# Ranking edges by bin with three counts in one fp32 word, and table entries of 16 bits loaded in pairs

## The diff under test

The 49 bins become 51, in three sets of 17. An edge's one-hot is made for its bin's number within the set, 17 one-hots in all; it is weighted by 1, 256 or 65536 according to the set, so that one fp32 scan counts three bins in the three bytes of a word. The scan runs in three lots (6, 6 and 5 one-hots), TensorE sums the picked words in fp32, and VectorE cuts out each edge's byte. The start of a bin is written as two bf16 halves that lie in one 32-bit word; ScalarE picks that word, 51 times in all, into 17 buffers in place of 7, and TensorE adds the halves as 480 bf16 columns into three banks, one for each set, from which VectorE selects by predicated copies. In the last three rankings these additions are spread over 14 groups of tiles in place of 7, and the ranking starts 14 groups ahead of the end of its chunk. The two tables of offsets hold 16-bit entries that are loaded two in a word and split with a mask and a shift in registers; VectorE loads 2 words for every group, where it loaded 8 for every two groups, and TensorE 4 words for every two groups, where it loaded 4 for each.

```diff
-BG = 7
+
+
+DG = 3
+GB = -(-NB // DG)
+NBP = DG * GB
+LOTS = [(0, 6), (6, 12), (12, 17)]
+GP = max(b - a for a, b in LOTS)
+PB = GB
 CHUNKS = [240] * 5
-assert sum(CHUNKS) == EC and NB % BG == 0
+assert sum(CHUNKS) == EC and max(CHUNKS) < 256 and LOTS[-1][1] == GB
...
+SPREAD = 14
...
-LW = 8
+LW = 2
...
-        oh = view(CMAX * NB // 2, [NB * CMAX], BF16)
+        oh = view(CMAX * GB // 2, [GB * CMAX], BF16)
+        word, upper1, upper2, weight = (view(CMAX // 2, [CMAX], BF16) for _ in range(4))
+        unit = view(CMAX, [CMAX], F32)
+        byte = view(CMAX, [CMAX], I32)
...
         cnt_at = top[0]
-        seen = view(CMAX * NB // 2, [NB * CMAX], F16, at=cnt_at)
-        picked = view(BG * CMAX, [BG, CMAX], F32, at=cnt_at + CMAX * NB // 2)
+        seen = view(2 * GP * CMAX, [2, GP * CMAX], F32, at=cnt_at)
+        ohw = view(CMAX * GP // 2, [GP * CMAX], BF16, at=cnt_at + 2 * GP * CMAX)
+        pick_at = cnt_at + 2 * GP * CMAX + GP * CMAX // 2
+        picked = view(PB * CMAX, [PB, CMAX], F32, at=pick_at)
+        picked_b = view(PB * CMAX, [PB, 2 * CMAX], BF16, at=pick_at)
         oht = view(PR * PW * CAPMAX // 2, [PR, PW, CAPMAX], BF16)
...
-        tab = sb("tab", [1, TPAD], I32)
-        tab_s = sb("tab_s", [1, TPAD], I32)
+        tab = sb("tab", [1, TPAD], U16)
+        tab_s = sb("tab_s", [1, TPAD], U16)
...
+        tab_w, tab_sw = (v[0:1, :].bitcast(I32) for v in (tab, tab_s))
...
+        ps_count, ps_base = ps_rank[1][:, 2 * NBP:2 * NBP + CMAX], [ps_rank[0], ps_idx, ps_val]
...
-            rounds = min(TG[k] // W // TURN, CHUNKS[k + 1] // PW // MIX) if k + 1 < K else TG[k] // W // TURN
+            more = units[k + 1] if k + 1 < K else 0
+            rounds = min(QUADS[k] // TURN, more // MIX) if more else QUADS[k] // TURN
 
...
-            if k + 1 < K:
-                for u in range(rounds * MIX, CHUNKS[k + 1] // PW):
+            if more == rounds * MIX > 0:
+                finish(k + 1)
+            first = QUADS[k] - SPREAD
+            for q in range(rounds * TURN, QUADS[k]):
+                if k + 2 < K and q >= first:
+                    if q == first:
+                        rank_first(k + 2)
+                    for g in range(NBP * (q - first) // SPREAD, NBP * (q - first + 1) // SPREAD):
+                        rank_group(k + 2, g)
+                apply_turn(k, 0, q)
+                u = rounds * MIX + q - rounds * TURN
+                if u < more:
                     perm_turn(k + 1, 0, u)
-                finish(k + 1)
-            groups = NB // BG
-            for q in range(rounds * TURN, QUADS[k]):
-                if k + 2 < K and q >= QUADS[k] - groups:
-                    if q == QUADS[k] - groups:
-                        rank_first(k + 2)
-                    rank_group(k + 2, q - QUADS[k] + groups)
-                apply_turn(k, 0, q)
+                    if u == more - 1:
+                        finish(k + 1)
             if k + 2 < K:
                 rank_rest(k + 2)
 
...
+        def entries(eng, words, most):
+
+            return [nc.s_assert_within(e, 0, most, skip_runtime_bounds_check_because="the tables are "
+                                       "computed from counts of bins and places, which have these bounds")
+                    for w in words for r in [eng.snap(w)] for e in (r & 0xFFFF, r >> 16)]
...
+                dve.tensor_scalar(upper1[e, 0:c], t0[e, 0:c], float(GB), None, ALU.is_ge)
+                link(dve.tensor_scalar(upper2[e, 0:c], t0[e, 0:c], float(2 * GB), None, ALU.is_ge))
+                dve.tensor_scalar(weight[e, 0:c], upper1[e, 0:c], 255.0, 1.0, ALU.mult, ALU.add)
+                dve.tensor_scalar(unit[e, 0:c], upper1[e, 0:c], 1.0 / 256 - 1.0, 1.0, ALU.mult, ALU.add)
+                link(dve.scalar_tensor_tensor(out=word[e, 0:c], in0=upper1[e, 0:c], scalar=float(-GB),
+                                              in1=binb[e, 0:c], op0=ALU.mult, op1=ALU.add))
+                dve.scalar_tensor_tensor(out=weight[e, 0:c], in0=upper2[e, 0:c], scalar=65536.0 - 256.0,
+                                         in1=weight[e, 0:c], op0=ALU.mult, op1=ALU.add)
+                dve.scalar_tensor_tensor(out=unit[e, 0:c], in0=upper2[e, 0:c], scalar=1.0 / 65536 - 1.0 / 256,
+                                         in1=unit[e, 0:c], op0=ALU.mult, op1=ALU.add)
+                link(dve.scalar_tensor_tensor(out=word[e, 0:c], in0=upper2[e, 0:c], scalar=float(-GB),
+                                              in1=word[e, 0:c], op0=ALU.mult, op1=ALU.add))
+                dve.tensor_scalar(byte[e, 0:c], weight[e, 0:c], 255.0, None, ALU.mult)
...
             def rank_first(k):
                 c, e = CHUNKS[k], slice(0, EP)
-                oh2, seen2 = (v[e, 0:NB * c].rearrange("p (b c) -> p b c", c=c) for v in (oh, seen))
+                oh2 = oh[e, 0:GB * c].rearrange("p (b c) -> p b c", c=c)
                 prep(k)
-                for b in range(NB):
-                    ins = dve.tensor_scalar(oh2[:, b, :], binb[e, 0:c], iota_r[e, b:b + 1], None, ALU.is_equal)
+                for g in range(GB):
+                    ins = dve.tensor_scalar(oh2[:, g, :], word[e, 0:c], float(g), None, ALU.is_equal)
                 ins.then_inc(s_oh, 1)
                 dve.wait_ge(s_oh, k + 1)
 
-                link(dve.tensor_tensor_scan(seen[e, 0:NB * c], ones_f[e, 0:1].to_broadcast([EP, NB * c]),
-                                            oh[e, 0:NB * c], 0.0, ALU.mult, ALU.add))
-                link(dve.tensor_copy(upto[e, :].unsqueeze(2), seen2[:, :, c - 1:c]))
-                dve.tensor_copy(hist[e, 0:1], upto[e, 0:1])
-                link(dve.tensor_tensor(hist[e, 1:NB], upto[e, 1:NB], upto[e, 0:NB - 1], ALU.subtract))
+                for i, (a, b) in enumerate(LOTS):
+                    w = (b - a) * c
+                    mine = seen[e, i % 2, 0:w]
+                    ohw2, mine2 = (v.rearrange("p (b c) -> p b c", c=c) for v in (ohw[e, 0:w], mine))
+                    link(dve.tensor_tensor(ohw2, oh2[:, a:b, :],
+                                           weight[e, 0:c].unsqueeze(1).to_broadcast([EP, b - a, c]), ALU.mult))
+                    if i > 1:
+                        dve.wait_ge(s_count, k * len(LOTS) + i - 1)
+                    link(dve.tensor_tensor_scan(mine, ones_f[e, 0:1].to_broadcast([EP, w]), ohw[e, 0:w], 0.0,
+                                                ALU.mult, ALU.add))
+                    link(dve.tensor_copy(tiles_f[e, a:b].unsqueeze(2), mine2[:, :, c - 1:c]))
+                    dve.tensor_tensor(mine, mine, oh[e, a * c:b * c], ALU.mult).then_inc(s_pick, 1)
+
+                link(dve.tensor_copy(tiles_i[e, 0:GB], tiles_f[e, 0:GB]))
+                dve.tensor_scalar(base_i[e, 0:GB], tiles_i[e, 0:GB], 255, None, ALU.bitwise_and)
+                dve.tensor_scalar(base_i[e, GB:2 * GB], tiles_i[e, 0:GB], 8, 255, ALU.arith_shift_right,
+                                  ALU.bitwise_and)
+                link(dve.tensor_scalar(base_i[e, 2 * GB:NBP], tiles_i[e, 0:GB], 16, None, ALU.arith_shift_right))
+                link(dve.tensor_copy(upto[e, :], base_i[e, :]))
+
+                link(dve.tensor_copy(hist[e, :], upto[e, :]))
+                hist3, upto3 = (v[e, :].rearrange("p (r g) -> p r g", g=GB) for v in (hist, upto))
+                for a, b in LOTS:
+                    ins = dve.tensor_tensor(hist3[:, :, a + 1:b], upto3[:, :, a + 1:b], upto3[:, :, a:b - 1], ALU.subtract)
+                link(ins)
                 dve.sem_inc(s_hist, 1)
 
                 link(dve.tensor_tensor(upto[e, :], hist[e, :], upto[e, :], ALU.subtract))
-
-                def pick(g):
-                    at = slice(g * BG * c, (g + 1) * BG * c)
-                    dve.tensor_tensor(seen[e, at], seen[e, at], oh[e, at], ALU.mult).then_inc(s_pick, 1)
-                for g in range(2):
-                    pick(g)
                 dve.wait_ge(s_cum, k + 1)
 
-                link(dve.tensor_copy(tiles_f[:], ps_rank[1][:, 0:NB]))
-                link(dve.tensor_tensor_scan(tiles_inc[:], ones_f[:, 0:NB], tiles_f[:], 0.0, ALU.mult, ALU.add))
+                link(dve.tensor_copy(tiles_f[:], ps_rank[1][:, 0:NBP]))
+                link(dve.tensor_tensor_scan(tiles_inc[:], ones_f[:, 0:NBP], tiles_f[:], 0.0, ALU.mult, ALU.add))
                 link(dve.scalar_tensor_tensor(out=base[:], in0=tiles_inc[:], scalar=-1.0, in1=tiles_f[:],
                                               op0=ALU.add, op1=ALU.subtract))
-                link(dve.tensor_tensor(base[e, :], base[e, :], ps_rank[1][e, NB:2 * NB], ALU.add))
-                link(dve.tensor_tensor(base[e, :], base[e, :], upto[e, :], ALU.add))
-                dve.sem_inc(s_base, 1)
-                for g in range(2, NB // BG):
-                    pick(g)
+                link(dve.tensor_tensor(base[e, :], base[e, :], ps_rank[1][e, NBP:2 * NBP], ALU.add))
+                link(dve.tensor_tensor(base_i[e, :], base[e, :], upto[e, :], ALU.add))
```

(146 more changed lines are left out.)

## What the kernel has to compute

```python
for _ in range(2):
    h = segment_sum(adj_val[:, None] * h[adj_col], adj_row, num_segments=N)   # h: 12501 x 128, fp32
    acc = acc + h
graph_item_embs = acc / 3
...   # sessions of 50 places: gathers, tanh and sigmoid layers, a weighted sum sess_emb
scores = 12.0 * l2norm(sess_emb) @ l2norm(graph_item_embs).T                   # 1024 x 12501
```

## The kernel as it stood

| what | before |
|---|---|
| median of 3 runs | 4347.57 us |
| the profiled execution's own time | 4343.28 us |
| its span in the trace | 4341.5 us |
| TensorE matmul busy | 3111.5 us (72%) |
| VectorE busy | 3371.9 us (78%) |
| ScalarE busy | 1532.6 us (35%) |
| GpSimd busy | 2825.0 us (65%) |
| chain that ended last, largest engines | GpSimd 33%, VectorE 22%, issue 19%, TensorE 14% |

### One profiled run, no edit

The page is one execution under the profiler, slowest core; times in us unless marked ns, Lnnn a source line. Parts: engine busy times, 40 slices in busy tenths (PEclk is TensorE's granted clock), DMA queues, the critical chain, the costliest instruction groups (busy, mean ns, idle before and its releaser), DMA issues.

```text
span 4341.5 us, 84098 instructions
## 1 busy us (share of the span) xinstructions
PE 3111.5 (72%) x20541; PEld 2682.7 (62%) x20542; DVE 3371.9 (78%) x10606; ACT 1532.6 (35%) x4535; POOL 2825.0 (65%) x2771
## 2 busy tenths in 40 slices
PE   5959957994898499765566666656655654688888
PEld 4949957884888489765455555555555553454444
DVE  7979998999899899976777777777666666465665
ACT  5939915980795199200000000000000003454543
POOL 0067666667666757677677777777777776776640
PEclk9979988997999799998778888888888887898999
DMA  0011111111111111141431111111111114489983
GB/s 10 0 30 48 44 41 35 43 40 40 40 42 44 35 38 44 46 118 53 117 94 52 53 52 53 53 53 53 52 53 53 53 52 95 52 118 121 132 130 146
DMA packets 150575, 263.21 MB, mean 61 GB/s; under 512 B 48655, under 2 KB 101182, under 8 KB 145182
## 3 DMA queue, kind: packets, MB, share of 16 engines
q0 software_dynamic: 88000, 180.40, 21.1%
q1 hardware_dynamic: 7074, 51.86, 2.9%
q10 hardware_dynamic: 55228, 27.70, 2.3%
HBM read 195.73 MB, written 64.05 MB: 60 GB/s over the span
## 4 chain that ended last, share of the span: by engine, by line
POOL 33%; DVE 22%; issue 19%; PE 14%; DMA 6%; DVEq 3%; POOLq 1%; ACT 1%; ACTq 0%; SPq 0%
POOL arena L521 29%; DVE arena L749 6%; DMA scores<-arena 4%; POOL arena L537 4%; PE ps_app L1086 3%; PE ps_val L1048 3%; DVE arena L587 3%; DVE arena L717 3%; DVE arena L672 3%; PE ps_rank L1022 2%; PE ps_idx L1045 2%; DVE arena L679 2%; DMA arena<-combined_rows,idx 1%; PE ps_app L1130 1%; DVE arena L583 1%
## 5 line engine op out<-in xcount | busy, mean ns | idle before, releaser
L1086 PE MATMUL ps_app<-arena 128*128 x11520 | 1660.5, 305 | 821.5 <-SPq L442 375.0
L1086 PEld LDWEIGHTS ps_app<-arena 128*128 128x128 f32 x11520 | 1549.9, 216 | 928.6 <-issue 925.8
L521 POOL DMA_INDIRECT arena<-in_emb,arena x1175 | 1292.7, 1100 | 805.9 <-issue 346.3
L749 DVE TENSOR_TENSOR arena<-arena,ps_app 128x256 f32 x2880 | 1190.2, 413 | 486.7 <-PE ps_app L1086 465.7
L521 POOL DMA_INDIRECT arena<-h_rows,arena x1175 | 1134.6, 966 | 376.1 <-issue 374.9
L717 DVE TENSOR_SCALAR arena<-iota_r,arena 128x256 f32<-128x256 f32 x2880 | 1197.8, 417 | 119.0 <-issue 108.5
L1233 ACT ACTIVATE arena<-arena 125x128 bf16<-125x128 bf16 x3360 | 1061.9, 569 | 132.8 <-DVE arena L670 132.5
L1288 ACT ACTIVATE arena<-arena 128x128 f32 x70 | 20.6, 295 | 1870.1 <-ACTq L1281 1868.7
L1048 PE MATMUL ps_val<-arena 125*128 125x288 bf16 x3600 | 642.1, 287 | 0.0
L537 POOL DMA_INDIRECT arena<-combined_rows,idx x400 | 388.4, 971 | 190.4 <-issue 116.1
L1045 PE MATMUL ps_idx<-arena 125*128 125x288 bf16 x2400 | 495.9, 288 | 19.6 <-ACT arena L1233 19.4
(11 more groups left out here) (196 smaller groups left out, 2290.7 us busy)
## 6 DMA issues: line engine op xcount, KB each, us to landing
scores<-arena SPq DMA_DIRECT2D x32, 1280.0 KB, 22.6
arena<-in_emb,arena POOLq DMA_INDIRECT x1175, 2.5
arena<-h_rows,arena POOLq DMA_INDIRECT x1175, 2.5
scores<-arena SPq DMA_DIRECT2D x8, 1130.5 KB, 18.6
arena<-combined_rows,idx POOLq DMA_INDIRECT x400, 13.4
h_rows<-arena ACTq DMA_DIRECT2D x7, 896.0 KB
combined_rows<-arena ACTq DMA_DIRECT2D x7, 896.0 KB, 5.0
arena<-in_emb ACTq DMA_DIRECT2D x6, 896.0 KB
```

The costliest lines, as they stand in the source:

```text
L521: pool.indirect_dma_start(out=gath[:, at:at + D], out_offset=None, in_=table[:, :], in_offset=bass.IndirectOffsetOnAxis(ap=idx_s[:, TG0[k] ...
L749: ins = dve.tensor_tensor(part, part, ps_app[n][:, u, :], ALU.add)
L1086: ins = pe.matmul(ps_app[b][:, u, r * P:r * P + P], hot[:, b, u, r * P:r * P + P], gath[:, bass.ds(offs[u], D)], start=True, stop=True)
```

## Expected

VectorE was taken to set the first layer's pace, the gathers only from the last chunk's indices on. Rankings save 2 x 13 + 3 x (14 - 2 + 10) = 92 us, loads cost 10: 4266 us, range 4232 to 4308.

## On the chip

The kernel now needs 1.2% less time.

The changed kernel takes 4292.5 us (median; 4286.5 to 4296.1) against 4345.9 us in the same comparison: 0.9877 of the time before, with a 95% interval of 0.9859 to 0.9894, so 53 us or 1.2% faster.

What follows compares the result with a forecast made beforehand.

Steps and rivals of the forecast that it cites:

- The sum for the ranking: Five first-layer rankings: 2 x 13 + 3 x (14 - 2 + 10) = 92 us saved.
- the first two rankings: First two rankings: VectorE waits 17 us for base additions; permutation starts about 13 us earlier each time.
- the other three: Last three rankings: each saves 14 - 2 + 10 us, from VectorE's steps, bank reads and base additions.
- VectorE's part of a later ranking: VectorE's ranking steps up to the tables: saves some 14 us in each of the other three rankings.
- the prediction's own terms: VectorE, per ranking: one-hots 10 to 3.5 us, scan 24.7 to 8.6, picks to about 4.4; weighting 2.5, extra steps 7 added.
- The reads from three banks: VectorE, per later ranking: three reads of the bank in place of one give back 2 us.
- the spread and cheaper additions of the bins' starts: Last three rankings, TensorE: seven additions per four tiles (2.9 us) become 3.6 cheaper ones over 14 groups; 10 us each.
- What reaches the end: Gathers cannot start before the last chunk's indices, so time the five rankings lose ahead of them should reach the end.
- the term for the loads: VectorE loads bins once per group, not once per two, and splits words in registers: 10 us charged.
- The discount for fewer words: VectorE's loads of bins: waits on issue are 0.3 us each, but smaller loads may wait less.
- The strongest case on the other side: Loads and splits cost 0.4 us in each of 264 groups, 106 us, giving 4362 us; slower 0.04.

Runs made afterwards that it cites:

- run 40: No run number, 40 is microseconds: the timed run of the packed tables alone on the kernel before, 4383.8 us, 1.0091 of before, 40 us slower.

## Afterwards

### Why the prediction was right in direction, and what it mis-sized

The forecast was 4266 us, made of 92 us saved by the new ranking and 10 us given back by VectorE's smaller but more frequent loads of the bins; measured were 4292.5 us.

**The main cause.** The new ranking saves about 99 us (with it alone, and the tables as before, the kernel took 4244.5 us against 4343.4), and the packed tables give 40 to 50 of them back: with them alone the kernel took 4383.8 us, 40 longer, and with VectorE's loads alone put back the changed kernel took 4241.4 us, about 51 less (0.976 of before against 0.9877). With intervals of some 10 us either way the two figures agree. The price of the packing is VectorE's load of the bins: it makes one load of two words for each group of four tiles, where it made one of eight words for every two groups, and each such load takes nearly as long as the old one (0.53 and 0.60 us). In the timeline of the kernel after, VectorE waits on issue after the load, ahead of the next one-hot; two groups in a row:

```profile
1604.15 0.40 DVE L828 TENSOR_TENSOR arena<-arena,ps_app 128x256 f32 x1
1604.92 0.41 DVE L796 TENSOR_SCALAR arena<-iota_r,arena 128x256 f32<-128x256 f32 x1 [0.36 <-issue]
...
1609.03 0.41 DVE L828 TENSOR_TENSOR arena<-arena,ps_app 128x256 f32 x1
1609.81 0.41 DVE L796 TENSOR_SCALAR arena<-iota_r,arena 128x256 f32<-128x256 f32 x1 [0.36 <-issue]
```

A load takes 0.53 us in VectorE's queue; here 0.36 of it stand open, the rest lies under the addition before it. A permutation stretch (one chunk is permuted while the chunk before it is applied) has 48 groups, so 24 more loads, and the four such stretches grew by 9.9, 8.0, 8.6 and 9.3 us. In the last of them VectorE's waits on issue ahead of its one-hots rose from 7.1 us (20 waits) to 13.4 (33 waits), and its busy time from 244.1 to 246.8: together 9.1 of the 9.3 us, or 0.38 for each further load.

**The sum for the ranking held.** It was put at 92 us: 13 us for each of the first two rankings, where TensorE's additions of the bins' starts end sooner, and 22 for each of the other three. The trace with the new ranking alone has 26.8 us ahead of the first application and 66.0 in the three later rankings, 92.8 together, less 0.7 in the permutations; timed, it is 99 us with an interval of about 10 either way. In the first ranking ScalarE starts to pick 11.5 us earlier and drops a wait of 4.1 us for buffers, as forecast. VectorE's part of a later ranking, from the first step to the tables, fell from 52.1 to 38.2 us, 13.9 where 14 was forecast. That it fits so well is luck in part: the prediction's own terms (one-hots 6.5, scan 16.1 and picks 2.6 us saved, weighting 2.5 and extra steps 7 lost) add up to nearly 16, and the measured 13.9 holds a wait of 2.7 us for TensorE's sums of the histograms that it had not named. The reads from three banks and the steps behind them made the tail of a ranking, from the tables to the last index, about 3 us longer (4.5 to 7.6 in the ranking of chunk 2), where 2 was forecast. The rest, about 11 us a ranking, is left for the spread and cheaper additions of the bins' starts, where 10 was forecast; no run spread them differently, so that share is a remainder and not a measurement.

**What reaches the end.** The forecast was that all that is saved ahead of the last chunk's indices reaches the end, since the gathers, which set the pace from there on, cannot start before them. It does: the last chunk alone took 348.0 to 349.1 us in the kernels before and after and in all but one of the four experiments (346.8 in that one), and what follows it took 2215 to 2220 us. The additional loads of the second layer cost nothing that shows: with the packed tables alone VectorE's waits on issue there rose from 66.0 to 134.4 us, but its waits for TensorE's products fell from 321.9 to 231.2, and from the last chunk to the end the kernel took 2218.1 us where it had taken 2220.3.

**The step that failed** is the size of the term for the loads; that more loads would cost time was forecast. The prediction read 0.3 us of waiting on issue for each load from the trace, then said that smaller loads may wait less and charged 10 us. The traces have 41 us (1058.7 - 1022.7 in the permutations and 439.6 - 434.6 in the rankings with the packed tables alone), the timed run 40. The row had very nearly the right price: ahead of the last indices 264 groups are applied, so 132 more loads, and 132 x 0.3 = 40 us. The exact agreement is a balance of two stretches: about 0.37 us for each of the 96 further loads while a chunk is permuted, and about 0.14 for each of the 36 while one is ranked, where most loads stand open for only 0.12 or 0.13 us. The discount for fewer words was a guess; two words took 0.53 us and eight took 0.60. On this the Trainium skill ("DMA: Bandwidth & Descriptors", Latency and other measured facts) gives a tensor_load a floor of about 600 ns. That would fit eight words, 0.60 us, and nearly two, 0.53; but a load of four words took 0.34 us here, so it is no floor in this kernel, and the measurement decides.

**The rivals.** The strongest case on the other side was 0.4 us for loads and splits in each of the 264 groups, 106 us; it was less than half that. The mask and the shift in registers are not what the 40 us went to: with four packed words for every two groups and all splits kept, the kernel took 4217.0 us, 24 less than with plain loads of eight words and no splits in VectorE's registers (4241.4). The two kernels differ in the form of the load as well, so a small cost of the splits, hidden by the cheaper load, is not excluded. TensorE's half of the packing costs nothing that shows either: undoing VectorE's loads alone gave 4241.4 us, undoing both 4244.5.

**What the change left.** The ranking it brings, with VectorE's packed words loaded four at a time for two groups, is worth 126 us (0.9712 of before, 0.9689 to 0.9735). The change as made, with two words for each group, gets 53 of them.

### What to carry to other kernels

Price a load into registers by its count and by the measured time of its form, not by its bytes: find the load in the engine's queue, and read how much of it stands open as waiting on issue in the engine that sets the pace. Cutting the words of a load to a quarter while doubling the number of loads undid 40 to 50 of 99 us here. Count only the loads in stretches where the loading engine sets the pace: the same loads in the second layer cost nothing that shows. When a change has two parts that touch different stretches, sum the stretches one by one: a stretch that the main part doesn't touch and that still grew points to the other part.

### What the runs showed of the hardware that was not expected

The time of a register load doesn't simply rise with its words. The load of the landing table on TensorE's queue and that of the free table on GpSimd's, in the kernel before (8 entries of 16 bits; 1 entry of 16 bits):

```profile
L1079 PEldq TENSOR_LOAD <-tab_l x90: 1921/1927/3070, 312.1 to 3590.8; - x90
```

```profile
L515 POOLq TENSOR_LOAD <-tab_f x137: 270/274/701, 336.4 to 3584.4; - x137
```

So one 16-bit entry took 0.27 us and eight of them 1.93; in VectorE's queue two 32-bit words took 0.53, four 0.34 and eight 0.60. The form and not the engine seems to matter: TensorE's queue took 0.33 us for four 32-bit words too, and 0.53 for two 16-bit entries, in the kernel after:

```profile
L1154 PEldq TENSOR_LOAD <-tab_s x360: 327/332/971, 284.8 to 3565.1; - x180
```

```profile
L1157 PEldq TENSOR_LOAD <-tab_l x360: 521/526/1810, 285.5 to 3565.7; - x180
```

The numbers would fit a price of about 0.25 us for each access, where four 32-bit words go in one access and 16-bit entries or two words go one by one; no run changed the form or the alignment of a load by itself, so that reading stays open.

A scan costs nearly the same for each element in both forms: 24.66 us for 11,760 elements with a 16-bit result and 3.16 us for 1,440 with an fp32 result, 2.1 and 2.2 ns. What the three counts in a word saved is thus their number of elements alone.
